# Fused group-norm attention, relative attention and mixture of experts: ScalarE's exponentials put ahead of its copies, and the small work around them rearranged

### What does this kernel compute?

```python
# layer 0, x is (4, 128, 16, 16)
hn = group_norm(x, gamma, beta)                        # 32 groups of 4 channels
q, k, v = conv1x1(hn, Wq, bq), conv1x1(hn, Wk, bk), conv1x1(hn, Wv, bv)
scores = jnp.einsum('bcm,bcn->bmn', q, k) * C ** -0.5
x = x + conv1x1(jnp.einsum('bcn,bmn->bcm', v, jax.nn.softmax(scores, axis=2)), Wp, bp)
# layer 1, on tokens t of (4, 256, 128)
def _L1_attn_ref(x, ...):                              # 8 heads of 16
    xn = (x - mu) * jax.lax.rsqrt(var + 1e-05) * ln_g + ln_b
    q, k, v = jnp.split(xn @ w_qkv + b_qkv, 3, axis=-1)
    p = (pe @ w_pos).reshape(T, H, DH)
    scores = (qk + _skew(qp)) / jnp.sqrt(jnp.float32(D))
    return out_of(jax.nn.softmax(scores, axis=-1), v) @ w_ffn + b_ffn
t = t + _L1_attn_ref(_ln_t(t), ...)
# 8 experts, the 2 best of each token, 128 -> 512 -> 128
t = t + _moe_forward(_ln_t(t), Wr, br, W1, b1, W2, b2)
```

### What was edited?

The 128x128 group matrix is no longer a part of the early table (now 14 KB) but is made on GpSimd by a memset and two affine selects, and the table is loaded through ScalarE's queue, before anything else there, where it stood second in SyncE's. The fills use a ready-made constant of ones instead of a zero tile, with eight fills of 512 ahead of the group product (before: five and one of 256) and four behind it (before: five). The copies of two bias vectors spread over 128 columns are gone; TensorE reads the vectors broadcast. In the layer norm, the variance step and the power are done for each tile by itself, and VectorE applies the norm to both tiles (before: GpSimd to tile 0). The values of layer 1 are the second product of TensorE's list behind the first keys (before: behind the relative products of pair 0), and VectorE copies them out (before: ScalarE). ScalarE now does the exponentials of heads 0 to 3, the copy of pair 0, heads 4 and 5, the copy of pair 1, heads 6 and 7, and the copy of head 7; VectorE copies pair 2 and head 6. TensorE's transposes of a pair stand ahead of the mix of the pair before.

```diff
@@ -39,17 +39,14 @@
 SCALE = float(C) ** -0.5
 HIGHEST = 3.0e38
 H_BANKS, Y_BANKS, AHEAD = 3, 2, 2
-START_FILL, GROUP_FILL, SOFT0_FILL, NORM_FILL = 5, 5, 1, 7
+START_FILL, GROUP_FILL, SOFT0_FILL, NORM_FILL = 8, 4, 1, 7
 MIX0_FILL, X1_FILL, VEPS_FILL, XNT_FILL = 1, 1, 3, 2
-E_GROUP, E_VEC = 0, 128
 V_GAMMA, V_BETA, V_BK, V_LNG, V_LNB, V_BK1, V_BQ, V_BQ1, V_BV, V_BP, V_BV1, V_BFFN, V_MHALF, V_IOTA = (
     0, 1, 2, 3, 4, 5, 7, 8, 10, 11, 12, 13, 14, 16)
 V_SIGNS = V_IOTA + EXPERTS
 VECS = V_SIGNS + IN_GROUP - 1
-BY_ROWS = V_MHALF - V_BV1
-E_COLS = E_VEC + VECS
 W_Q, W_K, QK_COLS = 0, 128, 256
 W_IDENT, W_V, W_P, W0_COLS = 0, 128, 256, 384
...
@@ -94,7 +91,7 @@
         ident = w0_sb[:, W_IDENT:W_IDENT + P]
         def vec(n):
-            return e_sb[:, E_VEC + n:E_VEC + n + 1]
+            return e_sb[:, n:n + 1]
         x_sb = sb("x_sb", [P, T])
...
@@ -151,12 +147,13 @@
         h = sb("h", [P, EXPERTS, FT, P])
         acc = sb("acc", [P, C])
         warm = sb("warm", [P, 1])
-        zeros = sb("zeros", [P, 512], BF16)
+        group = sb("group", [P, GROUPS, IN_GROUP])
+        ones = nc.const_aps.tensor(1.0, [P, 512], BF16)
         x_in, early_in, qk_in, w0_in, a_in, b_in, m_in, w1_in, w2_in, b2_in = map(
             sem, ["x_in", "early_in", "qk_in", "w0_in", "a_in", "b_in", "m_in", "w1_in", "w2_in", "b2_in"])
-        dve_step, zeros_ready = sem("dve_step"), sem("zeros_ready")
-        nbq_ready, rows1_ready = sem("nbq_ready"), sem("rows1_ready")
+        dve_step, group_step, group_ready = sem("dve_step"), sem("group_step"), sem("group_ready")
+        nbq_ready = sem("nbq_ready")
         moments0_ready, gn_full, gveps_ready, grstd_ready, xg_ready, hn_ready = map(
             sem, ["moments0_ready", "gn_full", "gveps_ready", "grstd_ready", "xg_ready", "hn_ready"])
         wvp_full, wvp_ready = sem("wvp_full"), sem("wvp_ready")
...
@@ -197,7 +194,7 @@
         mix0_ps = [bank[2][:, 0:C], bank[3][:, 0:C]]
         xnT_ps = [bank[0][:, 0:P], bank[1][:, 0:P]]
         q1_ps = [bank[4][:, 0:TURNED], bank[5][:, 0:TURNED]]
-        k1_ps, v1_ps = [bank[6][:, 0:T], bank[7][:, 0:T]], bank[0][:, 0:TT * C]
+        k1_ps, v1_ps = [bank[6][:, 0:T], bank[7][:, 0:T]], bank[2][:, 0:TT * C]
         NEAR0, NEAR1, ALL = 0, P, 2 * P
@@ -221,7 +218,6 @@
         @block.sync
         def _(sp):
             sp.dma_start(x_sb[:], x).then_inc(x_in, 16)
-            sp.dma_start(e_sb[:], early).then_inc(early_in, 16)
             sp.dma_start(qk_sb[:], w_qk).then_inc(qk_in, 16)
             sp.dma_start(w0_sb[:], w_l0).then_inc(w0_in, 16)
             sp.dma_start(b_sb[:], l1_pos).then_inc(b_in, 16)
@@ -239,7 +235,15 @@
         @block.gpsimd
         def _(pool):
-            mhalf = e_sb[:, E_VEC + V_MHALF:E_VEC + V_MHALF + TT]
+            mhalf = e_sb[:, V_MHALF:V_MHALF + TT]
+
+            nc.gpsimd.memset(group[:], 1.0 / IN_GROUP).then_inc(group_step, 1)
+            pool.wait_ge(group_step, 1)
+            nc.gpsimd.affine_select(group[:], group[:], [[-IN_GROUP, GROUPS], [0, IN_GROUP]], ALU.is_ge, 0.0, 0, 1
+                                    ).then_inc(group_step, 1)
+            pool.wait_ge(group_step, 2)
+            nc.gpsimd.affine_select(group[:], group[:], [[IN_GROUP, GROUPS], [0, IN_GROUP]], ALU.is_ge, 0.0, IN_GROUP - 1, -1
+                                    ).then_inc(group_ready, 1)
             nc.gpsimd.memset(v1[:], 0.0).then_inc(v1_zeroed, 1)
             nc.gpsimd.memset(rel[:], 0.0).then_inc(rel_zeroed, 1)
@@ -249,11 +253,9 @@
             nc.gpsimd.tensor_tensor(grstd[:], gveps[:], mhalf[:, 0:1], ALU.pow).then_inc(grstd_ready, 1)
-            pool.wait_ge(veps_ready, 1)
-            nc.gpsimd.tensor_tensor(rstd[:], veps[:], mhalf, ALU.pow).then_inc(rstd_ready, 1)
-            pool.wait_ge(rstd_ready, 1)
-            nc.gpsimd.tensor_scalar(xn[:, 0], x1[:, 0], mv[:, 0, 0:1], rstd[:, 0:1], ALU.subtract, ALU.mult
-                                    ).then_inc(xn_pool, 1)
+            for m in range(TT):
+                pool.wait_ge(veps_ready, m + 1)
+                nc.gpsimd.tensor_tensor(rstd[:, m:m + 1], veps[:, m:m + 1], mhalf[:, 0:1], ALU.pow).then_inc(rstd_ready, 1)
             def turn_sum(pair):
                 nc.gpsimd.tensor_tensor(qr[:, 2 * pair:2 * pair + 2], turned[:, 2 * pair:2 * pair + 2, 0:TURNED],
@@ -274,12 +276,9 @@
         @block.scalar
         def _(act):
+            nc.scalar.dma_start(e_sb[:], early).then_inc(early_in, 16)
             act.wait_ge(early_in, 16)
             nc.scalar.activation(warm[:], vec(V_MHALF), ACT.Exp)
-
-
-            rows = e_sb[:, E_VEC + V_BV1:E_VEC + V_MHALF].unsqueeze(2).to_broadcast([P, BY_ROWS, P])
-            nc.scalar.copy(by_rows[:], rows).then_inc(rows1_ready, 1)
             act.wait_ge(k0_full, 1)
@@ -303,7 +302,7 @@
             act.wait_ge(res_full, 1)
             nc.scalar.copy(res[:], res_ps).then_inc(res_ready, 1)
-            act.wait_ge(xnT0_full, 1)
+            act.wait_ge(xnT_full, 1)
             nc.scalar.activation(xnT[:, 0:P], xnT_ps[0], ACT.Identity, bias=vec(V_LNB), scale=vec(V_LNG)).then_inc(xnT_act, 1)
             act.wait_ge(q1_full, 2)
             nc.scalar.activation(qs[:, 1], q1_ps[1], ACT.Identity, bias=nbq[:, 2:3], scale=-SCALE).then_inc(qs_act, 1)
@@ -312,11 +311,6 @@
                 nc.scalar.activation(k1[:, g], k1_ps[g], ACT.Identity, bias=vec(V_BK1 + g)).then_inc(k1_ready, 1)
             act.wait_ge(qt_full, PAIRS)
             nc.scalar.copy(code3[:], psum[:, 2:4, 0:2 * TURNED]).then_inc(code3_ready, 1)
-            act.wait_ge(v1_zeroed, 1)
-            act.wait_ge(v1_full, 1)
-            nc.scalar.copy(v1[:, :, :, DH:2 * DH], v1_ps.rearrange("p (m h d) -> p m h d", m=TT, h=HEADS)
-                           ).then_inc(v1_ready, 1)
-
             def l1_exp(hd):
                 act.wait_ge(s1_ready, hd + 1)
                 nc.scalar.activation(s1[:, hd], s1[:, hd], ACT.Exp, bias=ntop1[:, hd:hd + 1], scale=-1.0,
@@ -328,11 +322,14 @@
                 src = n if first == last else bank[S1_BANK[first]]
                 nc.scalar.copy(s1T[:, first:last + 1].rearrange("p h b t -> p (h b t)"), src).then_inc(s1T_act, 1)
-            for pair in range(PAIRS):
-                l1_exp(2 * pair)
-                l1_exp(2 * pair + 1)
-                if pair < PAIRS - 1:
-                    l1_turn(2 * pair, 2 * pair + 1)
+            for hd in range(4):
+                l1_exp(hd)
+            l1_turn(0, 1)
+            l1_exp(4)
+            l1_exp(5)
+            l1_turn(2, 3)
+            l1_exp(6)
+            l1_exp(7)
             l1_turn(HEADS - 1, HEADS - 1)
...
@@ -431,24 +426,33 @@
                 dve.wait_ge(stats_ready, m + 1)
                 nc.vector.bn_aggr(mv[:, m], stats[:, m]).then_inc(mv_ready, 1)
+            def shrunk_variance(m):
+                dve.wait_ge(mv_ready, m + 1)
+                nc.vector.tensor_scalar(veps[:, m:m + 1], mv[:, m, 1:2], 1.0 + EPS_LN, EPS_LN * EPS_LN, ALU.mult, ALU.add
+                                        ).then_inc(veps_ready, 1)
+
             residual(0)
             moments(0)
             residual(1)
             mean_variance(0)
             moments(1)
+            shrunk_variance(0)
             mean_variance(1)
-            dve.wait_ge(mv_ready, TT)
-            nc.vector.tensor_scalar(veps[:], mv[:, :, 1], 1.0 + EPS_LN, EPS_LN * EPS_LN, ALU.mult, ALU.add
-                                    ).then_inc(veps_ready, 1)
-            dve.wait_ge(rstd_ready, 1)
-            nc.vector.tensor_scalar(xn[:, 1], x1[:, 1], mv[:, 1, 0:1], rstd[:, 1:2], ALU.subtract, ALU.mult
-                                    ).then_inc(xn_dve, 1)
-
-            dve.wait_ge(xnT1_full, 1)
+            shrunk_variance(1)
+            for m in range(TT):
+                dve.wait_ge(rstd_ready, m + 1)
+                nc.vector.tensor_scalar(xn[:, m], x1[:, m], mv[:, m, 0:1], rstd[:, m:m + 1], ALU.subtract, ALU.mult
+                                        ).then_inc(xn_ready, 1)
+
+            dve.wait_ge(xnT_full, 2)
             nc.vector.tensor_scalar(xnT[:, P:T], xnT_ps[1], vec(V_LNG), vec(V_LNB), ALU.mult, ALU.add).then_inc(xnT_dve, 1)
             dve.wait_ge(nbq_ready, 1)
             dve.wait_ge(q1_full, 1)
             nc.vector.tensor_scalar(qs[:, 0], q1_ps[0], -SCALE, nbq[:, 1:2], ALU.mult, ALU.add).then_inc(qs_dve, 1)
+            dve.wait_ge(v1_zeroed, 1)
+            dve.wait_ge(v1_full, 1)
+            nc.vector.tensor_copy(v1[:, :, :, DH:2 * DH], v1_ps.rearrange("p (m h d) -> p m h d", m=TT, h=HEADS)
+                                  ).then_inc(v1_ready, 1)
             turns = b_sb[:, B_TURN:B_TURN + 2 * TURNED].unsqueeze(1).to_broadcast([P, 2, 2 * TURNED])
             near0 = b_sb[:, B_MASK:B_MASK + P].unsqueeze(1).to_broadcast([P, 2, P])
@@ -495,6 +499,8 @@
                 other_kind(pair)
                 l1_scores(2 * pair)
                 l1_scores(2 * pair + 1)
+            dve.wait_ge(s1T_full, HEADS - 2)
```

(68 more changed lines are left out.)

### What does the profiler show before the change?

One profiled execution on the slowest core, in us unless ns is written; L12 is line 12 of the kernel. 1 busy time (PEld: TensorE's weight loads), 2 busy tenths in 40 slices (PEclk: granted clock), 3 DMA queues, 4 the chain that ended last, 5 costly groups with the idle time before them and its releaser, 6 DMA issues.

```text
span 57.8 us, 974 instructions; the slowest of 8 cores (56.0 to 58.5 us)
## 1 busy us (share of the span) xinstructions
PE 49.4 (85%) x352; PEld 37.4 (65%) x352; DVE 27.0 (47%) x96; ACT 24.7 (43%) x76; POOL 8.5 (15%) x14
## 2 busy tenths in 40 slices
PE   1954999999969999999995919996899999999930
PEld 0303369769327677887982516551899999999920
DVE  1042524777341195658699005443067444224650
ACT  5303015760111530291194693920099656765300
POOL 6920400000450007075000000003000000000000
DMA  0788899999999999830000000000000000000001
GB/s 0 160 102 168 211 284 300 361 317 329 329 295 306 306 340 329 342 144 0 0 0 0 0 0 0 11 0 0 0 6 0 0 0 0 0 0 0 0 0 45
DMA packets 1588, 6.77 MB, mean 117 GB/s; under 512 B 304, under 2 KB 944, under 8 KB 1328
## 3 DMA queue, kind: packets, MB, share of 16 engines
q1 hardware_dynamic: 1584, 6.72, 38.8%
HBM read 6.66 MB, written 0.07 MB: 116 GB/s over the span
## 4 chain that ended last, share of the span: by engine, by line
PE 52%; issue 23%; DMA 6%; POOL 6%; DVE 5%; ACT 2%; POOLq 1%; SPq 1%; DVEq 0%
PE psum L561 46%; DMA e_sb<-in_early 6%; POOL turned L268 2%; PE psum L686 2%; POOL xn L255 2%; PE psum L622 1%; POOL rstd L253 1%; POOL qr L259 1%; DVE x L423 1%; POOLq L75 1%; ACT code L314 1%; DVE stats L428 1%; ACT xnT L307 1%; PE psum L689 1%; SPq L223 1%
## 5 line engine op out<-in xcount | busy, mean ns | idle before, releaser
L348 ACT ACTIVATE h<-psum,m_sb 128x128 f32<-128x128 f32 x32 | 9.0, 379 | 6.2 <-PE psum L561 6.2
L561 PE MATMUL psum<-zeros 128*128 128x512 bf16 (+1 forms) x26 | 8.9, 472 | 1.3 <-DVE zeros L370 1.2
L561 PE MATMUL psum<-xmT,w_sb 128*128 128x128 f32 x64 | 8.4, 277 | 0.5 <-DVE xmT L522 0.5
L561 PE MATMUL psum<-w_sb,h 128*128 128x128 f32 x64 | 8.1, 275 | 0.0
L561 PEld LDWEIGHTS psum<-xmT,w_sb 128*128 128x128 f32 x64 | 7.7, 192 | 0.6 <-issue 0.6
L561 PEld LDWEIGHTS psum<-w_sb,h 128*128 128x128 f32 x64 | 7.6, 192 | 0.0
L561 PEld LDWEIGHTS psum<-zeros 128*128 128x128 bf16 x26 | 3.0, 123 | 4.1 <-issue 1.9
L555 DVE SCALAR_TENSOR_TENSOR acc<-psum,comb,acc 128x128 f32<-128x128 f32 x8 | 2.8, 351 | 5.8 <-PE psum L561 5.8
L686 PE MATMUL psum<-b_sb,qr 128*128 128x256 f32 x16 | 5.0, 393 | 0.0
L329 ACT COPY s1T<-psum 128x512 f32<-128x512 f32 (+1 forms) x4 | 2.1, 532 | 4.9 <-PE psum L695 4.9
L695 PE MATMUL psum<-w_sb,s 128*128 128x128 f32 x16 | 3.0, 290 | 1.2 <-ACT s L322 1.2
(11 more groups left out here) (129 smaller groups left out, 68.3 us busy)
## 6 DMA issues: line engine op xcount, KB each, us to landing
w_sb<-in_w SPq DMA_DIRECT2D x2, 2048.0 KB, 17.6
b_sb<-in_l_pos SPq DMA_DIRECT2D x1, 769.0 KB, 7.4
a_sb<-in_l_in SPq DMA_DIRECT2D x1, 576.0 KB, 9.0
b_sb<-in_b SPq DMA_DIRECT2D x1, 512.0 KB, 20.7
w_sb<-in_w_l SPq DMA_DIRECT2D x1, 192.0 KB, 5.1
x_sb<-in_x SPq DMA_DIRECT2D x1, 128.0 KB, 2.5
qk_sb<-in_w_qk SPq DMA_DIRECT2D x1, 128.0 KB, 3.9
e_sb<-in_early SPq DMA_DIRECT2D x1, 77.5 KB, 3.5
```

The source lines that it names most:

```text
L348: nc.scalar.activation(h[:, e, f], bank[h_banks[e % H_BANKS]][:, f * P:(f + 1) * P], ACT.Gelu_apprx_tanh, bias=m_sb[:, M_B1 + tile:M_B1 + ...
L561: return nc.tensor.matmul(dst, lhsT, rhs, start=start, stop=stop)
```

### How fast was the old version?

| | |
|---|---|
| time, median of 3 (lowest to highest) | 61.85 us (61.67 to 64.03) |
| profiled execution, its own time | 60.58 us |
| span of the profiled execution, slowest core (page) | 57.8 us (cores 56.0 to 58.5) |
| PE, PEld busy | 49.4 us (85%), 37.4 us (65%) |
| DVE, ACT, POOL busy | 27.0, 24.7, 8.5 us |
| chain that ended last | PE 52%, issue 23%, DMA 6%, POOL 6%, DVE 5%, ACT 2% |
| early table, 77.5 KB: issue to landing | 3.5 us |

### What was expected?

Outside the experts' stage, bound by TensorE and untouched, waits in chains of short steps across engines were taken to count. 1.07 + 0.6 + 0.4 + 2.5 = 4.6 us, so 61.85 becomes about 57.3 us, range 56.1 to 59.3.

### Did it help?

New time over old: 0.946, so faster.

The changed kernel takes 58.3 us (median of 4 runs, 57.79 to 58.81) against 61.76 us (61.19 to 64.03) before: 0.946 of the time, 95% interval 0.931 to 0.962. Faster by about 3.5 us; 57.3 us was forecast.

The account below looks back on a forecast made before the run.

Parts of the forecast that it names:

- Attention: Layer 1's attention: with exponentials ahead and values moved, the last exponential begins near 32.3 instead of 34.94 us; 2.5 us counted.
- the values' 0.44 us: Second attention: the values' products leave TensorE's chain at 24.75 us, saving 0.44 us, of which 0.15 comes back earlier.
- Norm: Layer norm: GpSimd's half takes 0.87 us where VectorE needs 0.35, second root overlapped; projections start some 0.4 us earlier.
- Table: Start: the smaller early table, asked for at once from ScalarE's queue, should arrive before x; 1.07 us gained.
- the matmul begins near 4.2: Start: after the 0.24 us scaling the group matmul begins near 4.2 us instead of 5.27.
- Clock: Start: eight fills close a 1.5 us gap, so TensorE's higher level may precede the projections; 1.0 us possible, 0.6 counted.
- Strongest counter-argument: Fewer fills behind the group matmul: low level until 18 us, some 5 us of passes doubled, end near 62.5; slower 0.02.
- the start's 1.67 us: Start to first residual: forecast gain of 1.67 us, from the table's 1.07 and the clock's 0.6.

### Why was the prediction right in its range and missed in the start?

**Main cause.** ScalarE's order in layer 1's attention made the gain. Before, it put each pair's copy of transposes ahead of the next exponentials, so it waited for TensorE and then kept TensorE waiting: head 7's scores were done at 32.43 us and its exponential began at 34.94. With the exponentials ahead it begins 0.20 us behind its scores. The stretch from layer 1's projections to the first expert product fell from 23.05 to 20.70 us; with that order put back, together with ScalarE's copy of pair 2 and TensorE's order of transposes and mixes, it was 23.02, and the time 0.985 of the kernel before instead of 0.946 (on another chip, each against the kernel before on its own). The shares of these three were not parted. Of the 3.2 us by which the longest core's span fell, 2.3 are this, 0.54 the norm and 0.31 the start.

**Attention, 2.5 forecast, 2.35 measured.** Right in size and in cause. One term inside was wrong: the prediction took the values' 0.44 us out of TensorE's chain and gave 0.15 back. They cost as much where they went. VectorE began the first pair's mask 5.95 us behind the first projection before (18.33 to 24.28) and 6.37 behind it after (17.48 to 23.85), and head 7's scores are done 14.10 us behind it before, 14.07 after. With the exponential stage as before, the move of the values, and of their copy to VectorE, was worth 0.03 us (23.02 against 23.05). Whether it is worth something under the new order was not tried.

**Norm, 0.4 forecast, 0.54 measured.** Right, from the timelines alone. The first root is asked for when the first tile's variance is known, and the second (1.07 us for both) runs while VectorE applies the first; both halves take VectorE 0.35 us where GpSimd needed 0.87 for one.

**Table, 1.07 forecast, 0.49 measured on the longest core.** The step that failed is "the matmul begins near 4.2". The table was there by 3.15 us, but making the group matrix on GpSimd (memset 0.20, two selects of 0.53 and 0.52 us) pushed the 1.80 us memset of the relative scores from 1.40 to 2.80 us, onto VectorE's scaling of the moments. The scaling took 0.97 us instead of 0.23 and ended with the memset; the group product began at 4.78. With the memsets put behind hn, the normalised input of the projections, it took 0.23 on every core, and the product began at 4.21 on five of eight: the forecast moment. The Trainium skill, page "SBUF — State Buffer", section "Who interferes with whom", says that a tensor_scalar can enter a mode that needs the port pair shared with GpSimd, and that whichever engine starts second is fully blocked. The trace agrees: the end times are 4.63 and 4.60, and with the memsets moved a tensor_scalar that reads PSUM kept its 0.35 us under the same 1.80 us memset.

The same step read one core. In the kernel before the group product began at 5.15 to 5.27 us on three cores, at 3.88 to 4.18 on the other five; the changed kernel has it at 4.77 on seven and at 5.07 on one. It came 0.4 to 0.5 us earlier on the late cores and 0.6 to 1.1 later on the rest. The first residual came 0.31 us earlier on the latest core (13.96 to 13.65), but 0.23 later as a mean of the cores (12.64 to 12.87). With the old start alone put back, on another chip, it started at 13.00 us as a mean and 13.94 on the latest core, and with the new start there at 13.01 and 13.60: nothing as a mean, about 0.3 us on the core that counts.

**Clock, 0.6 forecast, about 0.2 lost on the longest core.** From the group product to the first residual it took 8.69 us before and 8.87 after. The prediction was right that TensorE would reach its high level sooner: on five of eight cores the fills behind the group product go at 0.26 us each, where before none of the eight had them all at that pace (0.43 on the longest core). It missed that four such fills are over in 1.03 us. TensorE is then idle for 1.12 us, and on two of the eight cores (0 and 6) the granted clock fell to 0.50 between 7 and 9 us and was back at 1.00 by 11. These were the longest cores, 55.2 and 55.3 us against 53.7 to 54.8. Over all traced kernels the clock fell on 8 of 17 cores with that gap, and on none of 16 that were at the high level without it. The gap alone does not do it: of the 17, the nine that had the high level before the first eight fills were over (3.18 to 3.48 us for these fills instead of 3.57) include all eight that lost it. So the level that came earliest, and was followed by two idle times (0.46 to 0.69 us before the group product and 1.12 behind the fills), is the one that fell. That is a pattern over 17 cores; no run changed one of these things on a core that had the level that early. With eight fills behind the group product the gap was 0.24 us and no core fell, but none of its cores had the level that early either. The Trainium skill, page "TensorE: Matmul & The Clock Gate", section "Part 1: The HAM clock gate (the "warmup" mystery)", says that a gate passes the full or half the clock by how busy TensorE has been, and that the same kernel differs from run to run in how many of its first products are slow. The traces agree: in one execution of one program two cores were at the high level before 4.4 us, three more in the fills behind the group product, and three only during the projections or right behind them. How long a gap is safe stays open; gaps of 0.95 to 0.97 us, on three cores, did no harm, but these cores had not had the level early.

**Strongest counter-argument.** The low level until 18 us, with an end near 62.5, did not come; where the clock fell it was back by 11 us. On another chip three cores of the changed kernel kept the low pace through the first scores (2.05 us instead of 1.10) and started the first residual at 15.0 to 15.1, so the risk was real, at a smaller price.

**Sum.** 4.6 us forecast, 3.5 measured (3.2 in the spans of the longest cores), and 58.3 us lies inside the range of 56.1 to 59.3. In the spans, 1.36 of the start's 1.67 us are missing on the longest core, and 0.15 of the attention's; the norm gave 0.14 more. The total is inside the range because the attention, which had the largest term, was right; the start was not, and the width of the range covered it.

### What carries over to other kernels?

In an engine's list, put what is ready ahead of a step that waits for another engine that waits for this one: two in-order engines in turns cost 2.3 us here with no work removed. Before giving GpSimd new work, look at what it pushes back and at what VectorE does then: 1.25 us of work on an idle GpSimd moved a memset onto the critical 0.23 us. Read every core of the chip, not the longest alone. A fixed number of fills has two lengths (eight took 3.57 us at the low level and 1.9 at the high one): four left 1.12 us idle at the high level, and eight, which closed that gap to 0.24, began the projections 1.2 us later on the six cores at the low level (0.961 of the kernel before, against 0.946 with four).

### What did the runs show of the hardware?

- A GpSimd memset of 1.80 us held a VectorE tensor_scalar on SBUF operands even though that is only 3 elements wide: 0.97 us instead of 0.23, while the 0.43 us bn_stats, also from SBUF, ran at its usual length under the same memset.
- With a 1.12 us idle stretch of TensorE soon after it reached the high level, the level was lost on 8 of 17 cores, for about 4 us; all 8 were among the 9 that had reached it before 4.4 us. Cores 0 and 6 of the changed kernel began layer 1's projections 1.4 to 1.6 us after core 4, which kept it.
- With interleaved exponentials and copies the level was also lost late in the attention: TensorE busy 0.83 to 0.86 of 2.00 us, then a granted clock of 0.50, and a stage of 24.5 us instead of 23.05, on 3 of 16 cores; others with 0.83 of 2.00 kept it.
- The granted clock reads 1.00 ahead of its first change though fills of 512 columns take 0.43 us; the pace of the passes shows the level there.
